# Attention: ScalarE copies the transposed attention, and the normed tokens move behind the next shift; delta loop: spikes widened by ScalarE, with a new order of its steps

### What does this kernel compute?

```python
x = x + attn @ Wo                      # softmax(q k^T / 8, causal), 16 heads of 64
x = x + ctx @ wo.T + bo                # softmax over the context, 16 heads of 8
...
def step(carry, ins):                  # the delta rule, token after token
    s, mem = carry
    mem = DECAY * mem + dt
    ...                                # spike = 1 where mem > THR
    mem = mem - spike * THR
    alpha = sigmoid(at + asp * spike)
    beta = sigmoid(bt[..., None] + sum(spike * bsp, -1))
    ...                                # alpha = 1 and beta = 0 where no spike
    s = s * alpha[..., None]
    pred = einsum('bhk,bhkv->bhv', kt, s)
    s = s + (beta * kt)[..., None] * (vt - pred)[:, :, None, :]
    out = einsum('bhk,bhkv->bhv', qt, s)
# then: norm of out, gate, Wo, residual, a feed-forward with silu, residual
```

### What was edited?

In the attentions the copy `d_at` of VectorE is taken out and ScalarE does it (`a_at`), behind the second exponential of step 4p + 1. `normed("self", p + 2)` moves on VectorE from behind `total` to behind the shift of step 4p + 2. In the delta loop `spikes` moves from GpSimd to ScalarE, ahead of `w_out(it, 5)`. The order of the steps is changed on all four engines: on TensorE k2, k3 go ahead of the second `t_ss`, `f_cb` behind `products(2, 0)`, `f_bk` behind `products(5, 1)`, the pieces of `t_ff`, `values` and `f_au` are spread, and the second `f_kr` goes behind `o`; on VectorE all of `f_al` goes ahead of `t_y`, and `turned(2, 0)` and `t_z` behind it; on GpSimd `residual` goes behind level 3. ScalarE's list follows. The diff, cut:

```diff
+                    def a_at(g):
+                        act.wait_ge(s["at_ps"], g + 1)
+                        if g >= 1:
+                            act.wait_ge(s["wo_ps"], g)
+                        act.activation(attT[:, :, :].rearrange("p b t -> p (b t)"), J[at_fill["at", g, 0] % 2][:, 0:256], ACT.Copy)\
+                            .then_inc(s["at"], 1)
...
                         if n + 1 in order:
                             a_exp(n + 1, 1)
+                        if ok(p - 2):
+                            a_at(p - 2)
...
-                    def d_at(g):
-                        d_copy("at", g, 0, attT[:, :, :].rearrange("p b t -> p (b t)"), 256, s["at"])
...
                         if n + 1 in order:
                             total(n + 1)
-                        if ok(p + 2):
-                            normed("self", p + 2)
...
                             out_cross(p - 1, 0)
-                        if ok(p - 2):
-                            d_at(p - 2)
                         n = 4 * p + 2
...
                             shift(n + 1)
+                        if ok(p + 2):
+                            normed("self", p + 2)
...
-                has("ss", it - 1, 0, 1, 2, 3)
+                has("ss", it - 1, 0, 1)
                 has("k", it + 1, 2, 3)
+                has("ss", it - 1, 2, 3)
...
                             products(it, 0, 1)
+                        if front:
+                            f_kq("k", it + 1, 2, 3)
+                        if core:
+                            products(it, 1, 0)
                         if tail:
                             t_ss(it - 1, 2, 3)
-                        if core:
-                            products(it, 1, 0)
-                        if front:
-                            f_kq("k", it + 1, 2, 3)
                         if core:
                             products(it, 1, 1)
                         if front:
                             f_kq("q", it + 1, 0, 1)
+                        if core:
+                            products(it, 2, 0)
+                        if front:
                             f_cb(it + 1)
-                        if core:
-                            products(it, 2, 0)
...
                             t_ff(it - 1, 1)
+                        if core:
+                            xw(it, 4, 1)
+                            products(it, 5, 1)
                         if front:
                             f_bk(it + 1, 0, 1)
                         if core:
-                            xw(it, 4, 1)
-                            products(it, 5, 1)
+                            ax(it, 5, 0)
                         if tail:
                             t_ff(it - 1, 2)
+                        if core:
+                            ax(it, 5, 1)
                         if front:
                             f_bk(it + 1, 2, 3)
                         if core:
-                            ax(it, 5, 0)
-                            ax(it, 5, 1)
+                            values(it, 0)
                         if tail:
                             t_ff(it - 1, 3)
+                        if core:
+                            xw(it, 5, 0)
                         if ahead:
                             f_au(it + 2)
                         if core:
-                            values(it, 0)
-                            xw(it, 5, 0)
+                            values(it, 1)
                         if tail:
                             t_dn(it - 1)
                         if core:
-                            values(it, 1)
                             xw(it, 5, 1)
...
                             y(it, 0)
                             y(it, 1)
+                            o(it, 0)
+                            o(it, 1)
                         if front:
                             f_kr(it + 1, 2, 3)
-                        if core:
-                            o(it, 0)
-                            o(it, 1)
...
+                    def spikes(g):
+                        act.wait_ge(s["spikes_in"], 16 * g)
+                        if g >= 2:
+                            act.wait_ge(s["cb_ps"], nth_of("cb", g - 2))
+                            act.wait_ge(s["al_rd"], nth_of("al", g - 2, 3))
+                        act.activation(SPK[g % 2].rearrange("p j (b t) -> p (j b) t", t=S), spk8[:, :, :].rearrange("p t n -> p n t"), ACT.Copy).then_inc(s["spikes"], 1)
...
                             x_out(it, 4, 1)
+                        if 1 <= it + 2 < NG:
+                            spikes(it + 2)
+                        if core:
+                            w_out(it, 5, 0, 1)
                         if tail:
                             t_silu(it - 1, 2)
                         if core:
-                            w_out(it, 5)
+                            w_out(it, 5, 2, 3)
+                            values(it, 0)
...
-                        pool.tensor_copy(SPK[g % 2].rearrange("p j (b t) -> p (j b) t", t=S), spk8[:, :, :].rearrange("p t n -> p n t")).then_inc(s["spikes"], 1)
...
                         if front:
                             f_al(it + 1, 0)
                             f_al(it + 1, 1)
-                        if tail:
-                            t_y(it - 1)
                         if core:
                             masked(it, 4, 0)
                             scale(it, 3, 0)
                             scale(it, 3, 1)
-                            turned(it, 2, 0)
                         if front:
                             f_al(it + 1, 2)
                             f_al(it + 1, 3)
                         if tail:
-                            t_z(it - 1)
+                            t_y(it - 1)
                         if core:
                             masked(it, 4, 1)
                             scale(it, 3, 2)
                             scale(it, 3, 3)
+                            turned(it, 2, 0)
+                        if tail:
+                            t_z(it - 1)
+                        if core:
                             turned(it, 2, 1)
...
                             masked(it, 6, 0)
+                            turned(it, 4, 0)
                         if tail:
                             t_hidden(it - 1, 1)
+                        if core:
+                            masked(it, 6, 1)
                         if front:
                             f_bk(it + 1, 0, 1)
                         if core:
-                            turned(it, 4, 0)
-                            masked(it, 6, 1)
+                            turned(it, 4, 1)
```

More of the change, by code:

```diff
@@ L2429, in _ @@
                             f_kq("q", it + 1, 0, 1)
-                            f_cb(it + 1)
                         if core:
                             products(it, 2, 0)
+                        if front:
+                            f_cb(it + 1)
                         if tail:
@@ L2695, in _ @@
                             w_out(it, 2)
+                            x_out(it, 2, 0)
+                            x_out(it, 2, 1)
                         if tail:
@@ L2734, in _ @@
                         if core:
-                            values(it, 0)
-                            x_out(it, 5, 0)
+                            values(it, 1)
                         if front:
@@ L2776, in scale_decay @@
                             pool.tensor_tensor(a_[:, :, 0, 0:1], a_[:, :, 0, 0:1], a_[:, :, 1, 0:1], ALU.mult).then_inc(s["scaled_decay"], 1)
-                    def spikes(g):
-                        pool.wait_ge(s["spikes_in"], 16 * g)
-                        if g >= 2:
-                            pool.wait_ge(s["cb_ps"], nth_of("cb", g - 2))
-                            pool.wait_ge(s["al_rd"], nth_of("al", g - 2, 3))
-                        pool.tensor_copy(SPK[g % 2].rearrange("p j (b t) -> p (j b) t", t=S), spk8[:, :, :].rearrange("p t n -> p n t")).then_inc(s["spikes"], 1)
                     def squares(kind, g):
@@ L2851, in _ @@
                             scale_decay(it, 2, 0)
-                        if tail:
-                            residual(it - 1)
-                        if core:
                             scale_k(it, 2, 1)
@@ L2863, in _ @@
                             scale_decay(it, 3, 1)
+                        if tail:
+                            residual(it - 1)
+                        if core:
                             scale_k(it, 4, 0)
@@ L2869, in _ @@
                             z_tok(it)
-                        if 1 <= it + 2 < NG:
-                            spikes(it + 2)
                 @block.vector
```

7 lines of the change are left out of this document (1 added, 6 removed).

### What does the profiler show before the change?

How to read it: one execution, slowest core, us unless ns; L and a number is a source line. 1 busy time by engine, 2 the same in 40 slices (tenths; PEclk the granted TensorE clock), 3 DMA queues, 4 the chain that set the end, 5 groups by cost and what they waited for, 6 DMA issues and landing times. The chain is left out here.

```text
span 2477.7 us, 76614 instructions
## 1 busy us (share of the span) xinstructions
PE 1942.9 (78%) x33175; PEld 1349.8 (54%) x33175; DVE 1508.1 (61%) x3258; ACT 1008.1 (41%) x2026; POOL 750.6 (30%) x825
## 2 busy tenths in 40 slices
PE   7998989899768663678898888988878679646674
PEld 4666666666556431255665655656556466444553
DVE  4756666666563469486767768696867134683334
ACT  3544444444322262346464645555554313212222
POOL 0111111111116440255253434362533101106663
PEclk9989899999759886699999989999999755557776
DMA  4000000000021201000000000000000020001114
GB/s 176 11 2 10 10 10 6 2 2 2 19 75 43 64 22 43 34 3 12 8 11 8 12 14 10 12 8 3 8 3 8 1 106 2 14 22 43 44 44 124
DMA packets 42511, 64.95 MB, mean 26 GB/s; under 512 B 5988, under 2 KB 27244, under 8 KB 41412
## 3 DMA queue, kind: packets, MB, share of 16 engines
q1 hardware_dynamic: 35140, 45.62, 5.6%
q0 software_dynamic: 7040, 14.43, 2.1%
HBM read 41.22 MB, written 18.81 MB: 24 GB/s over the span
## 5 line engine op out<-in xcount | busy, mean ns | idle before, releaser
L2768 POOL TENSOR_TENSOR delta_scaled_beta_k<-delta_scaled_beta_k,delta_decays 128x256 f32<-128x256 f32 x160 | 143.1, 916 | 198.2 <-PE bank L2337 198.2
L2897 DVE COPY_PREDICATED delta_neg_a_and_p_t<-delta_level_int,bank 128x512 f32<-128x512 uint8 x192 | 163.7, 920 | 35.6 <-PE bank L2337 30.0
L308 PE MATMUL bank<-attn_w_value_out,attn_z_self_t 128*64 128x512 f32 x512 | 144.8, 680 | 40.4 <-DVE attn_cross_attended_t L720 36.3
L697 POOL TENSOR_TENSOR attn_probs<-attn_probs,attn_row_sum 128x512 f32<-128x512 f32 x64 | 65.4, 1042 | 358.1 <-DVE attn_row_sum L779 358.1
L2337 PE MATMUL bank<-weights_sb,delta_scaled_beta_k 64*64 64x64 f32 x6144 | 121.4, 228 | 41.5 <-POOL delta_scaled_beta_k L2768 17.0
L599 ACT ACTIVATE attn_probs_t<-bank 128x512 f32<-128x512 f32 x128 | 71.3, 595 | 197.6 <-PE bank L407 197.6
L2565 ACT ACTIVATE delta_two_less_ax<-bank 128x512 f32<-128x512 f32 x160 | 86.1, 597 | 151.0 <-PE bank L2358 149.7
L2934 DVE STREAM_TRANSPOSE delta_inverse_t<-delta_inverse 64x512 f32<-64x512 f32 (+1 forms) x192 | 135.4, 705 | 13.9 <-ACT delta_inverse L2571 12.1
L2337 PEld LDWEIGHTS bank<-weights_sb,delta_scaled_beta_k 64*64 64x64 f32 x6144 | 108.5, 141 | 64.6 <-issue 60.1
L299 PE MATMUL bank<-attn_z_self_t,weights_sb 128*128 128x256 f32 x512 | 126.4, 386 | 6.7 <-ACT attn_cross_keys L579 3.0
L764 DVE TENSOR_REDUCE attn_row_max<-bank 128x8 f32<-128x512 f32 x128 | 82.4, 686 | 52.9 <-PE bank L377 28.3
(11 more groups left out here) (540 smaller groups left out, 4832.3 us busy)
## 6 DMA issues: line engine op xcount, KB each, us to landing
weights_sb<-in_w_moe_dram SPq DMA_DIRECT2D x1, 4352.0 KB, 17.3
z_rows<-moe_z_all SPq DMA_DIRECT2D x16, 256.0 KB, 2.3
weights_sb<-moe_outs SPq DMA_DIRECT2D x8, 512.0 KB, 7.2
weights_sb<-in_w_delta_dram SPq DMA_DIRECT2D x1, 2816.0 KB, 9.4
weights_sb<-in_ctx_tok_dram SPq DMA_DIRECT2D x8, 264.0 KB, 5.6
attn_x_channels<-in_x_dram SPq DMA_DIRECT2D x8, 256.0 KB, 3.5
weights_sb<-in_w_self_dram SPq DMA_DIRECT2D x2, 1024.0 KB, 7.3
attn_ctx_channels<-in_ctxT_dram SPq DMA_DIRECT2D x8, 256.0 KB, 2.9
```

Of the source, the lines that this page charges most:

```text
L308: last = pe.matmul(out_[64 * hh:64 * hh + 64, :], zA[:, g % 2, 64 * b:64 * b + 64], vo[:, hh, 512 * half:512 * half + 512], start=True, st ...
L2768: pool.tensor_tensor(r_[:, :, 0, :], r_[:, :, 0, :], a_[:, :, 1, 0:1].to_broadcast([128, T // (2 * c), c]), ALU.mult)\
L2897: last = dve.copy_predicated(second(AP[:, eo, hps(P), :, :, :].rearrange("p h b i n -> p (h b i) n"), c), m_, two[eo][:, :].rearrange("p ( ...
```

### How long did it take before?

| | us |
|---|---|
| median of 3 runs (2470.42 to 2480.76) | 2473.26 |
| profiled execution | 2479.49 |
| its span, first to last instruction | 2477.7 |

### What happened to the run time?

Change in run time: -3.6%.

The changed kernel takes **2386.97 us** (2383.04 to 2389.55), the kernel before 2476.78 in the same comparison: ratio 0.9638, 95% interval 0.9625 to 0.9651, 89.8 us less. The forecast was 112 us less, 2361; the time lies inside the range given, 26 us over the forecast and 2 over the likeliest case's own range. Of these 26 us, 22 are gain that did not come; the rest is that the kernel before measured 3.5 us more here than the 2473.26 that the forecast started from. The profiled execution took 2392.07 us with a span of 2390.3.

The account below looks back on a forecast made before the run. TensorE was taken as the fullest engine, so gains come from its idle and half-clock time. Attention 77 plus delta 35 made 112 us, from the median 2473.26 to 2361 us; range 2330 to 2408.

Parts of the forecast that it names:

- the likeliest case: Whole kernel: both the attention and the delta part work, 2330 to 2385 us, chance 0.66.
- Attention: Attention stage: TensorE's wait for the "at" copy goes whole in 12 periods, 77 us gained, lower bound 68.
- the rival that TensorE would fall to half for want of pauses: Attention stage: without pauses the clock falls; 2534 us with 20 us of half-clock work a period; chance 0.03.
- the late tokens: Attention stage: moved normed tokens arrive late, their transpose costs 2.66 us idle in 12 periods, 2393 us; chance 0.08.
- Delta: Delta loop: 13.9 + 10.0 + 11 = 35 us gained; bounds 64 us gained to 10 us lost.
- (a): Delta loop, VectorE: alpha copies ahead of t_y and the level-2 transpose remove 13.9 us of TensorE's waits in six iterations.
- (b): Delta loop, TensorE: f_bk behind level-4 and level-5 products, feed-forward spread; removes 10.0 us of f_bk's waits.
- (c): Delta loop, TensorE: k2, k3 before second t_ss, f_cb behind a product; counted nothing, new GpSimd wait of 1.8 to 4.2 us.
- the 22 us: Delta loop: extra time from TensorE's work at half clock, about 22 us over six iterations; half counted as gain, 11 us.
- (d): Delta loop: spikes' cast moves from GpSimd to ScalarE's pause, taken as 2.5 us each, upper price 3.92; counted nothing.
- Delta nothing: Delta loop: a VectorE and GpSimd scaling chain that TensorE's order doesn't shorten; attention gains only, 2396 to 2406 us; chance 0.19.
- the limits that were set for being wrong: Both stages: the forecast is wrong if the attention period stays above 37 us or the delta period above 113.

Follow-up runs that it names:

- kernel 1: Attention part alone (copy on ScalarE, normed tokens behind the shift), delta loop as before, against the kernel before: 2398.17 us, ratio 0.967.
- kernel 2: Only the copy moved to ScalarE, normed tokens and delta loop as before, against the kernel before: 2397.18 us, ratio 0.9671.
- kernel 9: The changed kernel with GpSimd's two late o_normed behind the first level-1 key scaling: 2378.47 us, ratio 0.9577 to the kernel before.
- kernel 12: The changed kernel with GpSimd's late o_normed behind the first level-1 scaling and squares of q behind all level-3 scalings: 2367.32 us, ratio 0.955 to before.
- kernel 11: The changed kernel with the cast of the spikes back on GpSimd, at the end of its round: 2393.88 us, ratio 0.9647 to the kernel before.
- kernel 10: The changed kernel with GpSimd's squares of q behind the first level-3 scaling and decay: 2394.87 us, ratio 0.9645 to the kernel before.
- kernel 3: Only the normed tokens moved behind the shift, copy still on VectorE, delta loop as before, against the kernel before: 2412.82 us, ratio 0.974.

### Why was the prediction right and where it failed?

**Attention: right.** The wait went whole, the period part from zv0 to the values became 5.75 us instead of 12.08, twelve times 6.33 is 76 us, and kernel 1 measured 78 to 86 where 77 stood; up to the delta loop its trace has 73.6. The copy takes 0.39 us, just under the two rows that bounded it. The clock in the stage is 1.00, so the rival that TensorE would fall to half for want of pauses fell. So did the late tokens: the transpose L290 (338.62) follows without idle time. That moving the tokens costs nothing was right; kernel 2 adds that it also brings nothing beside the copy.

**Delta: too high, 35 us forecast; 8 to 12 measured in the times (beside the attention part, and alone), 16 in the six rounds.** Of the 35, 23.9 were idle time and 11 clock; the six rounds became shorter by 8.6 us of idle time (686.0 - 596.3 = 89.7 before, 669.8 - 588.7 = 81.1 after) and 7.6 us of busy time. Step by step:

- (a) and (b), 13.9 + 10.0 us of waiting: the waits left as forecast. (b) alone is worth what was counted; (a) alone shows in the six rounds but is within the measurement in the times.
- **(c) is the step that failed**: "I count none of the 10.8 and 7.8 us of these waits ... so a wait of 1.8 to 4.2 us comes up there in place of those removed." The mechanism was there as foreseen: the level-2 product lost its cover and waits for GpSimd, 3.5 us each round. Its price was wrong. In idle time, six times 3.5 is 21.0 us against 10.8 - 1.2 + 7.8 = 17.4 removed. On top comes the lower clock behind each of the six gaps: with the full-clock times of 1.16 for the product and 1.95 for the count product, the six pairs are 10.2 us too long (1.64, 1.38 and 1.43 in the three shown above), a cost that stood in the bounds ("1.7, six times") and in the sum only by the halving of the 22 us. Alone, (c) cost 20 us. With the level-2 wait taken away by GpSimd's order (kernel 9), the six rounds are 686.0 - 651.9 = 34.1 us shorter than before, the size of the forecast; in the times it is 23 us under kernel 1 (0.967 to 0.9577) and 15 under the change, so that wait was the larger part of what was missing.
- Half of the 22 us at half clock, 11 us: the busy time of six rounds fell by 596.3 - 588.7 = 7.6, with the 10.2 us behind the new gaps already in it. That the whole of the 22 could be had was right in size: kernel 12, at clock 1.00, gets 19.4.
- Not in the prediction: the level-4 product already waited for GpSimd, and that wait grew from 10.2 to 13.3 us (34.3 less the 21.0).
- About 8 us more went into gaps of L2373 and L2342 for which the profile shows no releaser (8.8 to 13.8 and 6.0 to 9.0 us from before to after).
- (d) The cast takes 3.96 us on ScalarE, not 2.5; the upper bound of 3.92 taken from GpSimd was the better row. It cost nothing all the same (kernel 11).

Behind a gap, the prediction left open whether half clock follows "in some gaps" or in each long one. In the rows of the change it follows all six of the 3.5 us, either in the product itself (1.98 at 1544.47) or only in the next one (1.16, then 3.33, at 1433.52), and four of the six shorter gaps at level 4 (1.84 to 2.57) show none, while the one of 2.77 and another of 1.84 do. Not every gap of that length is followed by it: behind one of the six gaps of the same length in kernel 10 (3.49 us, at 1659.31) the pair took 1.16 and 1.95, full clock. The Trainium skill (TensorE: Matmul & The Clock Gate, Why this matters for your kernels) asks to keep such gaps out; the trace of the change agrees, with 10.2 us in six rounds, near the 10 us that the prediction had beside its sum.

For the cast the Trainium skill (ScalarE: Activation LUTs, What ACT_TABLE_LOAD costs) led to an estimate of 1.9 us; the trace has 3.96 for 2048 columns from bytes, and the measurement decides.

**The rivals.** "Delta nothing" (2396 to 2406) named the right chain, through GpSimd's scaling and the half clock behind the new gap; the result lies between it and the forecast. It wasn't a chain that no order can shorten: kernels 9 and 12 shorten it with GpSimd's list alone, to the 108 us a round that the forecast had expected of the change and below. The attention period (34 to 35 us foreseen: 330.00 - 295.44 = 34.56 between two starts of zv0) and the delta period (111.6) both stayed under the limits that were set for being wrong.

### What carries over to other kernels?

When a reordering removes waits of the bottleneck engine, follow the list of each engine that feeds the next step, and price the wait that comes up as idle time plus the work at half clock behind it; counting "one wait in place of another" as zero hid 20 us of cost in the edit by itself, and some 15 us in the whole change. Where a new wait shows up, look at what stands ahead of the releasing instruction in its own engine's list: two instructions nobody needed yet, moved behind one, were worth 15 us. Two edits that each remove the same wait are worth one of them, so time them apart.

### What did the runs show of the hardware?

- The lower clock level can set in late: behind a gap of 3.49 us the next 64 matmuls ran at full speed (1.16 us) and only the following 16 mostly at half (3.33 instead of 1.95); the granted clock is 1.00 from 1433.5 to 1434.5 us and 0.50 from 1435.5 to 1438. Looking at the first row behind a gap alone would have missed it.
- The gaps of 0.75 us in the attention stage (kernel 3) brought no lower clock: it is 1.00 from 100 to 500 us there, where the kernel before, with gaps of 2.96, has 0.91.
- ScalarE and GpSimd take nearly the same time for the transposing cast from bytes, 3.96 us here and 3.92 in the earlier trace rows.
- With the waits for other engines gone, TensorE still stands idle in pieces of 1 to 2 us with no releaser in the profile, 18.1 and 13.3 us in six rounds of kernel 12, more than before the change (6.0 and 8.8). What they are stays open.
